# Cutting the tiles of a low-rank matrix product from 32 by 128 to 32 by 64

## The diff under test

Each 32 by 128 tile of `V` becomes two tiles of 32 by 64, which write the lower and the upper 64 partitions of the same PSUM columns. The four row groups by two column halves are eight tiles side by side in the array.

```diff
                 for o in range(2):
                     for r in range(4):
                         q = slice(32 * r, 32 * r + K1)
-                        ins = mm(pp[:, 512 * r + 128 * o:512 * r + 128 * o + 128], v1[q, 128 * o:128 * o + 128], u1[q, :],
-                                 start=(o == 0), stop=(o == 1), skip_group_check=True)
+                        for m in range(2):
+                            w = 128 * o + 64 * m
+                            ins = mm(pp[64 * m:64 * m + 64, 512 * r + 128 * o:512 * r + 128 * o + 128], v1[q, w:w + 64],
+                                     u1[q, :], start=(o == 0), stop=(o == 1), skip_group_check=True)
                 ins.then_inc(p_v1, 1)
```

## What the kernel has to compute

```python
U = (mu @ W_dec + b_dec).reshape(B, IN_DIM + 1, K)      # K = 30, IN_DIM = 256
param = jnp.einsum('bik,kj->bij', U, V)                 # V is 30 x 256
weight, bias = param[:, :-1, :], param[:, -1, :]
out = jnp.einsum('bsd,bde->bse', x, weight) + bias[:, None, :]
...
x = x + _L1_cond_ref(x, cond_512, W_dec, b_dec, V)
```

## Where the time went without the edit

| | before |
|---|---|
| median of 3 runs | 443.48 us (443.42 to 446.78) |
| the profiled execution's own time, and its span | 445.99 us, 443.9 us |
| TensorE matmul busy | 395.6 us (89%), 4444 instructions |
| TensorE weight load busy | 234.7 us (53%) |
| VectorE busy | 343.6 us (77%) |
| ScalarE busy | 234.0 us (53%) |
| GpSimd busy | 178.9 us (40%) |
| TensorE's granted clock, mean | 0.955 of full speed |
| chain that ended last | TensorE 48%, VectorE 29%, issue 7%, ScalarE 6%, DMA 5% |

### One profiled run, no edit

The page is one execution under the profiler, slowest core; times in us unless marked ns, Lnnn a source line. Parts: engine busy times, 40 slices in busy tenths (PEclk is TensorE's granted clock), DMA queues, the critical chain, the costliest instruction groups (busy, mean ns, idle before and its releaser), DMA issues.

```text
span 443.9 us, 10714 instructions
## 1 busy us (share of the span) xinstructions
PE 395.6 (89%) x4444; PEld 234.7 (53%) x4444; DVE 343.6 (77%) x649; ACT 234.0 (53%) x348; POOL 178.9 (40%) x143
## 2 busy tenths in 40 slices
PE   5999687777879998999899989998998889989994
PEld 4798356445534555555555555564555445634532
DVE  0457769886897489878987898589839877997885
ACT  1011146884665477747774777477647766703110
POOL 3002999763044122442244224332543543246141
PEclk9999985869895999999999999999999999999998
DMA  6838999898775519671967193626364241323011
GB/s 216 335 107 223 241 234 314 230 283 268 157 203 142 191 24 256 203 238 29 285 168 240 31 302 102 191 36 207 97 191 85 111 140 51 102 95 95 1 48 47
DMA packets 93127, 72.34 MB, mean 163 GB/s; under 512 B 71443, under 2 KB 78679, under 8 KB 92695
## 3 DMA queue, kind: packets, MB, share of 16 engines
q1 hardware_dynamic: 88503, 54.07, 44.3%
q0 software_dynamic: 3424, 11.54, 8.3%
q10 hardware_dynamic: 1152, 6.05, 4.2%
HBM read 50.37 MB, written 21.27 MB: 161 GB/s over the span
## 4 chain that ended last, share of the span: by engine, by line
PE 48%; DVE 29%; issue 7%; ACT 6%; DMA 5%; POOL 2%; SPq 1%; DVEq 0%; POOLq 0%; ACTq 0%
PE ph L864 11%; PE ph L857 6%; PE pp L794 5%; PE pp L888 3%; PE pk L864 2%; PE pk L732 2%; DMA out<-h 2%; DVE h L1757 2%; DVE tT L1762 2%; PE ph L877 2%; DVE nm L1665 2%; DVE h L1749 2%; DVE es L1667 2%; PE pp L898 2%; DVE stats L1739 1%
## 5 line engine op out<-in xcount | busy, mean ns | idle before, releaser
L523 POOL TENSOR_TENSOR demod<-demod,neghalf 128x32 f32<-128x32 f32 x8 | 43.9, 5522 | 37.5 <-DVE demod L1598 37.5
L1279 ACT ACTIVATE bd<-kc,own 128x512 f32<-128x512 f32 x62 | 40.3, 715 | 0.0
L1268 ACT ACTIVATE bd<-kc,own 128x512 f32<-128x512 f32 x50 | 32.5, 720 | 0.0
L864 PE MATMUL ph<-tT,w 128*128 128x512 f32 x56 | 28.5, 656 | 1.0 <-DVE tT L1809 0.7
L560 POOL TENSOR_TENSOR attnT<-attnT,style 128x1024 f32<-128x1024 f32 x6 | 11.5, 1912 | 41.2 <-DMA attnT<-av_dram 41.2
L877 PE MATMUL ph<-w,hid 128*128 128x256 f32 x112 | 27.9, 392 | 0.0
L802 PE MATMUL pk<-ident,osb 128*128 128x128 f32 x128 | 21.5, 294 | 6.6 <-DVE osb L1677 2.8
L864 PE MATMUL ph<-x2T,w 128*128 128x512 f32 x56 | 25.8, 603 | 0.0
L864 PE MATMUL ph<-xnT,w 128*128 128x512 f32 x56 | 25.3, 594 | 0.5 <-DVE xnT L1994 0.5
L857 PE MATMUL ph<-hnT,w 128*128 128x512 f32 x56 | 25.7, 602 | 0.0
L1284 ACT ACTIVATE et<-pk,own 128x512 f32<-128x512 f32 x30 | 18.8, 681 | 10.5 <-PE pk L802 10.5
(11 more groups left out here) (327 smaller groups left out, 948.6 us busy)
## 6 DMA issues: line engine op xcount, KB each, us to landing
up_gb<-up_dram SPq DMA_DIRECT2D x10, 512.0 KB, 7.9
xin<-in_x SPq DMA_DIRECT2D x8, 512.0 KB, 5.2
kt<-k_dram SPq DMA_DIRECT2D x8, 512.0 KB, 5.0
vt<-v_dram SPq DMA_DIRECT2D x16, 256.0 KB
x1r<-x_dram SPq DMA_DIRECT2D x8, 512.0 KB, 8.3
av_dram<-av SPq DMA_DIRECT2D x8, 512.0 KB, 3.9
attnT<-av_dram SPq DMA_DIRECT2D x8, 512.0 KB, 4.1
down_gb<-down_dram SPq DMA_DIRECT2D x7, 512.0 KB, 6.5
```

The source lines that it names most:

```text
L523: gp.tensor_tensor(q, q, neghalf[:, 0:4 * CB].rearrange("p (l a b) -> p l a b", l=2, a=2), ALU.pow).then_inc(gs_dem, 1)
L864: ins = mm(bank[:, 512 * o:512 * o + 512], w1[:, k0 + k, 128 * o:128 * o + 128], x[:, k, :], start=start and k == 0, stop=stop and k == 1, ...
L1268: fn(kb[:, h, :, 16 * b:16 * b + 16], kc[:, h, :, :], ACT.Copy, scale=own4[:, 0, b:b + 1]).then_inc(s, 1)
L1279: fn(vb[:, h, :, 16 * b:16 * b + 16], vc[:, h, :, :], ACT.Copy, scale=own4[:, 1, b:b + 1]).then_inc(s, 1)
```

## Timing with the edit

New time over old: 1.0158, so slower.

The changed kernel takes 451.37 us (median of 4, 449.04 to 453.17), the one before 443.45 us (443.24 to 446.78) on the same chip: ratio 1.0158, 95% interval 1.009 to 1.0226. On another chip it took 455.91 us against 445.3 us: 1.0246 (1.0152 to 1.0339). A ratio leaves out executions that lie over 1.5% above the fastest of their kernel; a median counts all. The profiled executions are 450.72 us (span 448.9) after and 445.99 us (span 443.9) before.

A forecast was written before the change was run, and what follows sets the result against it. TensorE and VectorE alternate on the path, and the product's 8 x 0.73 = 5.8 us bounds any gain at 1.3%. Adding 0.005 us a chunk, 0.04 us in all, to the kernel before gave 443.5 us, 80% between 442.3 and 445.0.

The forecast's parts named there:

- TensorE is on the path at the product: Low-rank product, from the bias add into the next hidden-layer product: TensorE sets the end, 0.73 us a chunk, 5.8 us in all.
- The sum for the product itself: Low-rank product: 31 x 15 + 270 = 735 ns for 32 instructions, 0.005 us more a chunk, 0.04 us in the kernel.
- so nothing else moves: Rest of the kernel: results, buffers, waits and VectorE's work stay as they are; no time added beyond the product's 0.04 us.
- The way to a slower kernel that the prediction did name: Low-rank product: spacing stays 31 ns, group takes 1.23 us, 0.5 us more per chunk, 447.5 us; slower by over 1%: 0.04.

The follow-up runs named there:

- the shifted kernel without loss: Changed kernel with its twelve warm-up products cut into forty of 64 columns, 112 instructions more near the start: 444.37 us, ratio 0.9997 to the kernel before.
- the repeated change: The changed kernel, unaltered, run once more on another chip, against the kernel before: 455.91 us, ratio 1.0246.

## Afterwards

### Why the prediction was wrong

The main cause of the slowdown is TensorE's supply of instructions, and not the narrow tiles. TensorE's program arrives in blocks of 256 instructions. The change adds 32 in each chunk (16 products and 16 weight loads), and so slides the ends of the blocks along the program. Four of them came to lie within groups of small tiles, and there TensorE stood still for 1.21, 4.75, 0.80 and 0.57 us, 7.3 us in all, with nothing to wait for but its next instructions; each time it went on 1.43 to 1.47 us after a 16 KB instruction packet had ended. The profile of the kernel before lists no such gap.

- The forecast that TensorE is on the path at the product held in part. The product lies on the chain that ended last in five of eight chunks before and in six after. In the chunk from which the forecast was read it lies on it before (259.87 us), and after (263.14 us) VectorE does.
- The sum for the product itself was right to 0.04 us. It was forecast that 32 narrow instructions would start 15 ns apart and take 0.735 us in place of 0.73; they took 0.70 us, so (700 - 268) / 31 = 13.9 ns apart.
- The step that failed is the sentence that results, buffers, waits and VectorE's work stay as they are, "so nothing else moves". The instructions themselves moved, and every block end behind them. With the wide tiles kept and each product only cut in two, as many instructions as the change has, the gaps stood at the same instructions and the kernel took 1.0174 times as long as before (1.0085 to 1.0263), though up to 3.6 us of that can come from its own slower product.
- In two of three kernels undoing the shift undid the loss, with all narrow tiles in place. With 112 short instructions added near the start the gaps shrank to 1.1 us and the ratio was 0.9997 (0.9948 to 1.0047), where the unaltered change on the same chip had 1.0246 (1.0152 to 1.0339). With 32 instructions a chunk taken out just ahead of the product 3.0 us of gaps were left and the ratio was 1.0022 (0.9967 to 1.0078), with four of ten executions still at 449.98 to 452.78 us. In the third, with a like addition near the start, the gaps shrank to 0.9 us and a ratio of 1.011 (1.0026 to 1.0194) remained.
- The way to a slower kernel that the prediction did name, narrow tiles that overlap no better and keep 31 ns each for a time of 447.5 us, is not what happened. That figure lay nearer to the 451.37 us, but by another mechanism. The slower spacing did show with the wide tiles cut in two: 32 instructions in 1.18 us, 29 ns apart.
- The range, 442.3 to 445.0 us, was drawn around the product's own duration, and left no room for a shift of the code. The profile before had the material: 35 instruction packets of 16 KB for 8,888 loads and products; groups of 64 products and 64 loads, half a block, in 1.1 us; and DMA engines mostly busy in the first 110 us.

How much of the 7.9 us is gap and how much is clock is not settled. Of the gaps, about 6.0 us lie on the path, because the work behind the longest had to wait 1.4 us anyway. Behind the one at 218 us TensorE's granted clock was 0.72 over six microseconds, where it was 1.00 before, and the next eight products took 4.77 us and not 3.70; in a second profile of the change a longer gap at the same instruction, 1.44 us, had no such stretch behind it. Over whole executions the mean granted clock was 0.939 to 0.952 in the nine of the change and 0.952 to 0.970 in the 26 of the kernel before on the chips of the experiments; the two of these 26 at 0.952 took 450.56 and 451.09 us, and the two of the change at 0.952 took 449.04 and 450.72. So a part of the loss may come by way of the clock. Another stretch at the lower clock, near 140 us, stood in some profiles and not in others, whether they had the gaps or not. Between profiles that both have it the change was 6.5 us longer than the kernel before, and between two that both lack it 7.2 us longer than the shifted kernel without loss. And why one of the two kernels with an addition near the start stayed slow, with only 0.9 us of gaps, is open: in its profile a loaded operand was ready 2.7 us later than in the other, and that delay was not explained.

That a block comes late because its packet queues behind data packets was only read from the trace (81% of the DMA engines' time taken in the 3 us before the packet of the long gap); no run took the data traffic away. It is not needed for the shortest gap, where the DMA engines were mostly free: the block before it was worked off in 2.8 us, and the next was ready after 3.3.

### What to carry to other kernels

When a change alters the number of instructions on an engine that runs dense groups of short ones, look for idle time released by "issue" inside such groups, and count how far apart those places are: multiples of 256 here. A gain or a loss of 1 to 2% can then belong to where the blocks end and not to the change, so try the kernel with several counts of cheap instructions added early, and with several executions of each, before judging it: here one such addition undid the loss, one did not, and with one the kernel without the change took over 451 us in three of four executions. In the profile before, set the packets of the instruction queue beside the rate of the densest groups: a block that was worked off in 2.8 us was already too short for the next to come in time with the DMA engines mostly free, and with the engines full blocks of 2.3 to 5.2 us were too short.

### What the runs showed of the hardware

- In the profiled executions of the change and of the experiments, six kernels in all, TensorE has 19 gaps that no semaphore ended, and all stand at the same place of a 256-instruction block, within one instruction. They lasted 0.29 to 4.75 us.
- In each of the 19 TensorE went on 1.23 to 1.62 us after the end of a 16 KB instruction packet. In the long gap of the change the packet ended at 112.91 us, and TensorE went on at 114.37 us.
- Two tiles of 32 by 64 run beside each other so well that halving the tiles cost the product nothing: 32 instructions 13.9 ns apart, where 16 of 32 by 128 were (730 - 270) / 15 = 31 ns apart. The width of the tile made the difference and not the number of columns moved: 32 of 32 by 128 with 64 columns were (1180 - 270) / 31 = 29 ns apart.
- A gap of 0.8 us in dense work was followed by a granted clock of 0.72 over six microseconds, and 2.3 us were lost. In the repeated change a gap of 1.44 us at the same instruction was followed by a granted clock of 1.00 over four microseconds.
